# A new start-up order for a layer-norm, attention and routed projection kernel on eight cores

## The chip, the cores and the metric

The kernel runs on the 8 cores of one Trainium2 chip, four cores on each of two dies. The cores work independently of each other. The metric is the device time of the slowest core in microseconds (us).

## The reference

The input x has 4 batches of 2048 tokens with 2048 features. It is normalised without weights, goes through a 16-head attention with a dense output projection, and through a dense layer with a bias and a rank-16 correction chosen by a router among 8 experts; both results are added to x.

```
xn = (x - mean(x)) / sqrt(var(x) + 1e-5)
q, k, v = xn @ Wq.T, xn @ Wk.T, xn @ Wv.T            # 16 heads of 128
attn = softmax(q @ k.T * 128**-0.5) @ v
base = xn @ W_base.T + b_base
e = argmax(softmax(xn @ router_W.T))                  # one of 8 experts
delta = ((xn @ A[e].T) @ Bw[e].T) * 2
out = x + attn @ Wo.T + base + delta
```

## The kernel before

Two cores share a batch: each computes keys and values for all 2048 tokens of its batch and the output for 1024 of them. x comes in 8 tiles of 256 tokens; a tile is two halves of 128 tokens (a half is a "token tile", number t, here called V tile t when its values are computed). One half is one transfer from 32-bit to 16-bit numbers, 512 KB at its destination.

**The first stage (job 0)** normalises x and computes the values of the first four heads from the first value weights, which lie in four parts of 512 KB each (`load_wv(0, part)`); each part holds 4 of the 16 chunks of the contraction. For a tile i the steps are:

- TensorE adds up the features for the mean. For the four halves of tiles 0 and 1 this is `mean_token(t)`, 16 products with 128 columns. From tile 2 on it is `mean_parts(i)`, 16 products with 256 columns on quarters of the array, which VectorE copies out and splits into a rounded part and a rest (`mean_parts` of VectorE, two operations), and then `mean(i)`, two products that add the quarters.
- VectorE copies the mean row out and subtracts it from x in place (`centre_token(t)`, or `centre(i)` for both halves).
- ScalarE squares the centred halves (`square(i, k)`); TensorE adds the squares (`square_parts(i)`), VectorE splits the sums (`square_parts` of VectorE), TensorE adds the quarters (`variance(i)`), and ScalarE makes 1/sqrt from it with Ln and Exp (`rstd(i)`). `by_token(i)` of TensorE turns the row into a column and VectorE copies it to `r_s`.
- TensorE multiplies the centred halves with the value weights: `v_part(t, part)` is 4 products with 512 columns; the four parts of a V tile add up in one bank of the on-chip accumulator (banks 4 to 7 in turn). `v_part` waits for the weights of its part, for the centred half, and from V tile 4 on for the eviction of V tile t-4.
- ScalarE evicts a finished V tile with the row scale (`evict_v(t)`), and SyncE stores it to DRAM (`vs`), 128 KB each.
- VectorE scales x in place (`scale(i)`, after both V tiles of the tile have been computed) and forms the four differences of blocks (`token_sums(i)`) that the later products need.

**Jobs 1 to 7** are key and value projections in 28 units (`project(u)`). A unit computes a matrix product of 2 by 2 blocks with 7 block products instead of 8 (P1, P5, P6, P3, P7, P2, P4; each 8 products with 512 columns or 16 with 256). ScalarE keeps four intermediate results of a unit (`keep(u)`), VectorE makes four output blocks of it (`collect(u)`). Unit 0 and unit 1 need the token sums of tiles 0 to 3 and the weight sums of the first key weights (`key_sums`, `weight_sum` of VectorE); unit 2 needs all token sums. Units 0 and 1 write their output over the staging places of V tiles, so `collect(0)` and `collect(1)` wait for the stores of V tiles 8 to 11 and 12 to 15 (`d_v0`). After the units come one query unit, the attention of 16 heads with the base and query projections filled in between, and the output projection.

**What sets the order.** Every engine runs its own list written out by hand, and semaphores tie the lists together. An engine never passes over an instruction that waits. GpSimd issues all transfers that change the number type, in one queue: x, the value and key weights, and the copies of the output weights (`cast_wo`). Before the change its first entries are, with the halves of x by tile and half:

```
x0a x0b  wv0  x1a x1b  wv1 wv2 wv3  x2a x2b  x3a x3b ... x7a x7b  wk0 wk1 wk2 wk3
```

Behind these, the loads of the second value weights (job 2) wait until the last V tile has been computed (`t_v0` at 16), and write over the first ones. The sums over them are formed by VectorE behind `collect(2)` and are needed by unit 4. The lists of the first stage stand at the end of the functions of each engine: VectorE from `centre_token(0)` on, ScalarE from `square` and `rstd` for tiles 0 and 1 on, TensorE from `mean_token(0)` on. Before the change, TensorE's list runs the first four V tiles part by part, and then for each tile 2 to 7 a fixed pattern: two `v_part`, `mean_parts` of the next tile, two `v_part`, `square_parts`, one `v_part`, `mean` of the next tile, one `v_part`, `variance`, two `v_part`, `by_token`. Unit 0 starts when all of it is done.

Of the kernel before, what the change touches and what calls it, by code (L numbers as in the profile page):

```python
# [19 lines left out]
NC_ = 16  # L20
NX = 8
TW = 256
# [130 lines left out]
def build():  # L153
# [18 lines left out]
    with ExitStack() as top:  # L172
# [322 lines left out]
        def _(e):  # L495
            def load_x(i):
                for k in range(2):
                    e.dma_start(out=xhalf(i, k), in_=x_d[i, k]).then_inc(d_x[2 * i + k], 16)
# [36 lines left out]
            load_x(0)  # L535
            load_wv(0, 0)
            load_x(1)
            for part in range(1, 4):
                load_wv(0, part)
            for i in range(2, NX):  # L540
                load_x(i)
            load_wk(1)
            for job in range(2, 8):
                if job == 2:
                    e.wait_ge(t_v0, 16)
                else:
                    e.wait_ge(t_p, 28 * (job - 2))
# [32 lines left out]
        def _(e):  # L580
# [12 lines left out]

            def centre_token(t):
                e.wait_ge(t_m2, t + 1)
                row = mb_s[:, t * 128:(t + 1) * 128]
                e.tensor_copy(row, bank(1)[:, 0:128]).then_inc(s_mean, 1)
                e.wait_ge(s_mean, t + 1)
                x = chunks(t // 2, t % 2)
                e.tensor_sub(x, x, over_chunks(row)).then_inc(s_cen, 1)  # L600
# [7 lines left out]
            def centre(i):  # L608
                e.wait_ge(t_m2, i + 3)
                e.wait_ge(s_cen, 2 * i - 2)  # L610
                row = mb_s[:, (i % 2) * TW:(i % 2 + 1) * TW]
                e.tensor_copy(row, bank(1)[:, 0:TW]).then_inc(s_mean, 1)
                e.wait_ge(s_mean, i + 3)
                for k in range(2):
                    x = chunks(i, k)
                    e.tensor_sub(x, x, over_chunks(row[:, (1 - k) * 128:(2 - k) * 128])).then_inc(s_cen, 1)  # L616
# [23 lines left out]
            def token_sums(i):  # L640
                e.wait_ge(s_xn, 2 * i + 2)
                e.tensor_sub(xblk("T1", i), xblk("x12", i), xblk("x11", i)).then_inc(s_t, 1)
                if i >= 4:
                    e.wait_ge(s_t, 4 * i + 1)
                e.tensor_sub(xblk("T3", i), xblk("x22", i), xblk("x12", i)).then_inc(s_t, 1)
                e.wait_ge(s_t, 4 * i + 1)
                e.tensor_sub(xblk("T2", i), xblk("x22", i), xblk("T1", i)).then_inc(s_t, 1)
                e.wait_ge(s_t, 4 * i + 3)
                e.tensor_sub(xblk("T4", i), xblk("x21", i), xblk("T2", i)).then_inc(s_t, 1)
# [35 lines left out]
            def key_sums(*which):  # L685

                for p in range(2):
                    e.wait_ge(d_w[1][p], 16)
                for i in which:
                    weight_sum(s_ws, SLOT, 1024, i, 0)  # L690

            centre_token(0)
            centre_token(1)
            centre_token(2)
            square_parts(0)
            centre_token(3)
            by_token(0)
            square_parts(1)
            mean_parts(2)
            centre(2)  # L700
            by_token(1)
            scale(0)
            token_sums(0)
            for i in range(2, 8):
                if i < 7:
                    mean_parts(i + 1)
                if i == 7:
                    key_sums(0, 1, 2)
                square_parts(i)
                if i < 7:  # L710
                    centre(i + 1)
                if i == 7:
                    key_sums(3)
                scale(i - 1)
                by_token(i)
                if i < 5:
                    token_sums(i - 1)
            job_sums(1, 1)
            scale(7)

            def collect(u):

                c = 4 * u
                if u == 0:
                    token_sums(4)
                if u == 1:
                    token_sums(5)
                    token_sums(6)
                    token_sums(7)
                if u < 2:  # L730
                    for i in range(4):
                        e.wait_ge(d_v0[4 * u + i], 32)
                if u >= 2 and u < NU:
# [7 lines left out]
                e.wait_ge(t_p, 7 * u + 4)  # L741
                e.wait_ge(a_s, 4 * u + 3)
                e.tensor_add(out[1], bank(b + 1), snap(u, 2)).then_inc(s_c, 1)  # L743
                e.wait_ge(a_s, 4 * u + 4)
                e.tensor_add(out[3], snap(u, 2), snap(u, 1)).then_inc(s_c, 1)  # L745
                e.wait_ge(t_p, 7 * u + 6)
                e.tensor_add(out[0], bank(b + 2), snap(u, 0)).then_inc(s_c, 1)
                e.wait_ge(t_p, 7 * u + 7)
                e.tensor_copy(out[2], bank(b)).then_inc(s_c, 1)  # L749

            for u in range(NU):
                collect(u)
# [221 lines left out]
        def _(e):  # L974
# [28 lines left out]
            for i in range(2):  # L1003
                square(i, 0)
                square(i, 1)
                rstd(i)
            evict_v(0, 1, 2, 3)
            square(2, 0)
            square(2, 1)
            for i in range(2, 8):  # L1010
                rstd(i)
                if i < 7:
                    square(i + 1, 0)
                    square(i + 1, 1)
# [490 lines left out]
```

## Time and profile before

| | us |
|---|---|
| median of 3 runs | 994.07 |
| lowest, highest | 992.88, 1119.35 |
| the profiled execution's own time | 993.75 |
| its span on the slowest core (core 2) | 990.8 |
| spans of the eight cores | 986.0 to 990.8 |
| TensorE busy | 958.8 (97% of the span) |
| VectorE busy | 552.9 (56%) |
| ScalarE busy | 434.8 (44%) |
| GpSimd busy | 58.6 (6%) |

The span runs from the first to the last instruction of a core; the device time of the same execution is 993.75 us, 2.95 us more than the longest span. Busy time is the time in which an engine had an instruction under way; matmuls are pipelined, so a group of 8 products with 512 columns is listed as 1.9 us long although the next group starts 1.73 to 1.83 us after it. In the page's row of 40 slices TensorE is busy 4 tenths in the first slice (0 to 25 us), 7 tenths in the second, and 9 tenths or more in nearly all of the others. The times at which a stage begins and ends are read from the timelines, and the shares of the whole span say little about them.

### The profile page before, as it was taken

What the parts mean: (1) busy time and instruction counts of PE and PEld (TensorE: products, weight loads), DVE (VectorE), ACT (ScalarE), POOL (GpSimd) and SP (SyncE); (2) the same over time, 40 slices, a digit from 0 to 9 for tenths busy, and PEclk for the clock granted to TensorE, in tenths of its full rate; (3) what the DMA queues carried; (4) which work ended last, traced back from release to release, by engine and by line L of the source; (5) the groups of instructions that cost most, each with busy time, mean ns of one, the idle gap of its engine ahead of it and who ended that gap; (6) DMA issues with size and microseconds to landing.
All of it is one profiled execution on the core that took longest, in us unless ns stands there. A gap on an engine that the chain in (4) does not pass through costs nothing.

```text
span 990.8 us, 16429 instructions; the slowest of 8 cores (986.0 to 990.8 us)
## 1 busy us (share of the span) xinstructions
PE 958.8 (97%) x5300; PEld 498.7 (50%) x5348; DVE 552.9 (56%) x834; ACT 434.8 (44%) x460; POOL 58.6 (6%) x109
## 2 busy tenths in 40 slices
PE   4799999999999999999999999999999999999998
PEld 2344448844884488444444444444444444444443
DVE  2398842424242424233766666667777666776554
ACT  2357212111111111124776677777777767871000
POOL 5000101010101000000000000000000000011000
PEclk9899999999999999999999999999999999999999
DMA  9996828391919191649045362543444364219753
GB/s 133 171 157 116 140 73 132 83 159 55 152 61 165 59 157 58 137 166 180 22 99 157 65 175 60 150 103 109 118 128 118 81 176 107 43 30 278 282 176 126
DMA packets 51937, 122.87 MB, mean 124 GB/s; under 512 B 5296, under 2 KB 15536, under 8 KB 50608
## 3 DMA queue, kind: packets, MB, share of 16 engines
q0 software_dynamic: 16496, 58.86, 35.7%
q1 hardware_dynamic: 30752, 54.58, 16.6%
q10 hardware_dynamic: 4608, 8.39, 2.2%
q8 instruction: 46, 0.75, 0.3%
q14 instruction: 35, 0.29, 0.1%
HBM read 141.86 MB, written 38.80 MB: 182 GB/s over the span
## 4 chain that ended last, share of the span: by engine, by line
PE 84%; DVE 5%; DMA 4%; issue 3%; ACT 2%; POOL 1%; DVEq 0%; ACTq 0%; POOLq 0%
PE P L1232 16%; PE PPJ L1332 16%; PE P L1226 12%; PE P L1369 10%; PE PAV L1383 10%; PE P L1443 5%; PE PAV L1232 4%; DMA x_s<-x 3%; PE PAV L1226 3%; PE PAV L1443 2%; PE PPJ L1443 2%; PE PPJ L1171 1%; ACT st_s L1073 1%; DMA w_s<-wb 1%; DVE x_s L638 1%
## 5 line engine op out<-in xcount | busy, mean ns | idle before, releaser
L1073 ACT ACTIVATE st_s<-P,c_s 128x1024 bf16<-128x1024 f32 x205 | 226.6, 1113 | 86.0 <-PE P L1369 82.9
L1332 PE MATMUL PPJ<-x_s,w_s 128*128 128x512 bf16 x840 | 223.5, 379 | 0.1
L783 DVE TENSOR_TENSOR w_s<-w_s,st_s 128x1024 bf16<-128x1024 bf16 x192 | 132.4, 690 | 72.8 <-ACT st_s L1073 70.2
L1232 PE MATMUL P<-x_s,w_s 128*128 128x512 bf16 x760 | 168.6, 379 | 0.3 <-ACT snap_s L1033 0.3
L1369 PE MATMUL P<-q_s,x_s 128*128 128x512 bf16 x503 | 150.3, 379 | 1.9 <-ACT st_s L1073 1.2
L1332 PEld LDWEIGHTS PPJ<-x_s,w_s 128*128 128x128 bf16 x840 | 82.1, 98 | 99.0
L1232 PEld LDWEIGHTS P<-x_s,w_s 128*128 128x128 bf16 x760 | 74.2, 98 | 89.3 <-issue 0.7
L1226 PE MATMUL P<-w_s,x_s 128*128 128x256 bf16 x1056 | 118.7, 273 | 0.0
L1383 PE MATMUL PAV<-st_s,x_s 128*128 128x512 bf16 x389 | 114.5, 379 | 1.6 <-DVE x_s L788 0.4
L1226 PEld LDWEIGHTS P<-w_s,x_s 128*128 128x128 bf16 x1056 | 103.3, 98 | 12.6
L1369 PEld LDWEIGHTS P<-q_s,x_s 128*128 128x128 bf16 x512 | 49.0, 98 | 64.3 <-issue 9.6
L1026 ACT ACTIVATE snap_s<-P 128x512 f32<-128x512 f32 x29 | 17.3, 597 | 128.4 <-PE P L1232 73.0
L1073 ACT ACTIVATE w_s<-P,c_s 128x1024 bf16<-128x1024 f32 x51 | 56.8, 1113 | 21.3 <-PE P L1369 21.3
L1383 PEld LDWEIGHTS PAV<-st_s,x_s 128*128 128x128 bf16 x410 | 39.8, 98 | 48.9 <-issue 2.0
L1033 ACT ACTIVATE snap_s<-P 128x512 f32<-128x512 f32 x29 | 17.3, 597 | 86.0 <-PE P L1232 43.7
L743 DVE TENSOR_TENSOR st_s<-P,snap_s 128x512 bf16<-128x512 f32 x14 | 9.7, 692 | 68.9 <-PE P L1232 39.1
L745 DVE TENSOR_TENSOR st_s<-snap_s 128x512 bf16<-128x512 f32 x28 | 19.4, 693 | 46.5 <-ACT snap_s L1033 46.5
L1232 PE MATMUL PAV<-x_s,w_s 128*128 128x512 bf16 x192 | 45.4, 379 | 0.0
L743 DVE TENSOR_TENSOR st_s<-PAV,snap_s 128x512 bf16<-128x512 f32 x14 | 9.7, 692 | 61.2 <-PE PAV L1232 31.4
L783 DVE TENSOR_TENSOR w_s<-w_s 128x1024 bf16<-128x1024 bf16 x48 | 33.1, 690 | 18.2 <-ACT w_s L1073 17.4
L1171 PE MATMUL PAV<-w_s,x_s 128*128 128x512 bf16 x128 | 33.6, 406 | 4.0 <-DVE x_s L616 2.2
L749 DVE CAST st_s<-P 128x512 bf16<-128x512 f32 x28 | 19.4, 692 | 28.9 <-PE P L1232 16.2
(162 smaller groups left out, 942.8 us busy)
## 6 DMA issues: line engine op xcount, KB each, us to landing
x_s<-x POOLq DMA_DIRECT2D x16, 512.0 KB, 39.3
w_s<-wv POOLq DMA_DIRECT2D x16, 512.0 KB, 14.4
w_s<-wk POOLq DMA_DIRECT2D x16, 512.0 KB, 14.4
ks<-st_s SPq DMA_DIRECT2D x32, 256.0 KB, 3.8
w_s<-wq POOLq DMA_DIRECT2D x16, 512.0 KB, 7.2
x_s<-ks SPq DMA_DIRECT2D x16, 512.0 KB, 3.8
x_s<-vs SPq DMA_DIRECT2D x8, 1024.0 KB, 6.3
w_s<-wb POOLq DMA_DIRECT2D x16, 512.0 KB, 8.8
```

The source lines that it names most:

```text
L743: e.tensor_add(out[1], bank(b + 1), snap(u, 2)).then_inc(s_c, 1)
L745: e.tensor_add(out[3], snap(u, 2), snap(u, 1)).then_inc(s_c, 1)
L749: e.tensor_copy(out[2], bank(b)).then_inc(s_c, 1)
L783: e.tensor_add(sumbuf(h), sumbuf(h), pbuf(g)).then_inc(s_coll, 1)
L1073: e.activation(pbuf(g), PS[turn(h, t) % 2][:], AF.Exp, bias=c_s[:, 0:1], scale=SCALE).then_inc(a_turn, 1)
L1171: last = e.matmul(out, lhsT=xtok(c, t // 2, t % 2), rhs=w0[:, :, c * 256:(c + 1) * 256], start=(c == 0), stop=(c == NC_ - 1))
L1226: last = e.matmul(out[:, i * 256:(i + 1) * 256], lhsT=x[:, c * 128:(c + 1) * 128], rhs=w[:, c * 256:(c + 1) * 256], start=(first and i == ...
L1232: last = e.matmul(four(out), lhsT=w[:, c * 128:(c + 1) * 128], rhs=xgroup(OF_X[name], g, c), start=(first and c == 0), stop=(c == 7), skip ...
L1332: last = e.matmul(four(bank(b)), lhsT=w[:, c * 128:(c + 1) * 128], rhs=xgroup(OF_X[name], 0, c), start=(c == 0 and name in ("P1", "P5", "P ...
L1369: last = e.matmul(PS[turn(h, t) % 2][:, s * 512:(s + 1) * 512], lhsT=kbuf(h)[:, t * 128:(t + 1) * 128], rhs=qbuf(h)[:, s * 512:(s + 1) * 512],
L1383: last = e.matmul(PAV[:, s * 512:(s + 1) * 512], lhsT=vtile(h, t), rhs=pbuf(g)[:, s * 512:(s + 1) * 512], start=(t == 0), stop=(t == 15))
L1443: last = e.matmul(ybank(idx, k), lhsT=oblk(idx, OF_W[name])[:, c * 128:(c + 1) * 128], rhs=oin(OF_X[name], c), start=(c == 0 and name in ( ...
```

## The change

Nothing is added to or taken from the arithmetic. The order of instructions is changed on four engines, and one wait is added.

- GpSimd's queue begins `x0a wv0 wv1 x0b wv2 wv3 x1a x1b x2a ...`; the order from x2a on is the same as before.
- The loads of job 2 wait, besides the last V tile's product, for the landing of the stores of V tiles 12 to 15 (`d_v0[4]` to `d_v0[7]` at 32).
- Copying the mean row and subtracting it become separate entries (`token_row`, `mean_row`, and `centre(i, k)` by halves), `token_sums(i, ...)` can be called by single differences, `key_sums(q, ...)` by key block and single sum, `keep` and `collect` of unit 0 by single steps, and `project(0, ...)` by single block products.
- TensorE's, VectorE's and ScalarE's lists up to unit 0 are written out anew. On TensorE the statistics of tiles 6 and 7 (`square_parts(7)`, `variance(6)`, `by_token(6)`, `variance(7)`, `by_token(7)`) now stand between the block products of unit 0. On ScalarE the evictions of V tiles 12 to 15 stand among the steps of `keep(0)`. On VectorE the token sums of tiles 4 to 7 are no longer placed in front of `collect(0)` and `collect(1)`.

```diff
@@ gpsimd
-            load_x(0)
+            load_x(0, 0)
             load_wv(0, 0)
-            load_x(1)
-            for part in range(1, 4):
-                load_wv(0, part)
-            for i in range(2, NX):
-                load_x(i)
+            load_wv(0, 1)
+            load_x(0, 1)
+            load_wv(0, 2)
+            load_wv(0, 3)
+            for i in range(1, NX):
+                load_x(i, 0, 1)
             load_wk(1)
             for job in range(2, 8):
                 if job == 2:
                     e.wait_ge(t_v0, 16)
+                    for i in range(4, 8):
+                        e.wait_ge(d_v0[i], 32)
@@ vector
+            token_row(0)
+            centre_token(0)
+            token_row(1)
+            centre_token(1)
+            square_parts(0)
+            token_row(2)
+            centre_token(2)
+            scale(0)
+            token_row(3)
+            token_sums(0, 0)
+            centre_token(3)
+            token_sums(0, 1)
+            by_token(0)
+            token_sums(0, 2, 3)
+            mean_parts(2)
+            square_parts(1)
+            mean_row(2)
+            centre(2, 0)
+            centre(2, 1)
+            scale(1)
+            by_token(1)
+            mean_parts(3)
+            token_sums(1, 0, 1)
+            mean_row(3)
+            square_parts(2)
+            centre(3, 0)
...
+            by_token(4)
+            scale(4)
+            mean_row(7)
+            by_token(5)
+            centre(7, 0)
+            scale(5)
+            centre(7, 1)
+            token_sums(3, 3)
+            key_sums(0, 0, 1)
+            token_sums(4, 0)
+            key_sums(0, 2)
+            token_sums(4, 1)
+            key_sums(0, 3)
...
+            by_token(6)
+            scale(6)
+            collect(0, 0)
+            scale(7)
+            by_token(7)
+            token_sums(6, 0)
+            collect(0, 1)
...
+            collect(0, 3)
+            token_sums(6, 3)
+            token_sums(7, 0, 1, 2, 3)
@@ scalar
+            square(0, 0)
+            square(0, 1)
+            rstd(0)
+            square(1, 0)
+            square(1, 1)
+            evict_v(0, 1)
+            rstd(1)
+            square(2, 0)
+            square(2, 1)
...
+            rstd(5)
+            evict_v(9, 10, 11)
+            square(7, 0)
+            square(7, 1)
+            keep(0, 0, 1)
+            rstd(6)
+            keep(0, 2)
+            evict_v(12, 13)
+            rstd(7)
+            keep(0, 3)
+            evict_v(14, 15)
@@ tensor
+            mean_token(0)
+            v_part(0, 0, 1)
+            mean_token(1)
+            v_part(0, 2)
+            v_part(1, 0, 1, 2)
+            v_part(0, 3)
+            square_parts(0)
+            v_part(1, 3)
+            mean_token(2)
+            variance(0)
+            by_token(0)
+            v_part(2, 0)
+            mean_token(3)
+            v_part(2, 1, 2, 3)
+            v_part(3, 0, 1)
+            mean_parts(2)
+            square_parts(1)
+            v_part(3, 2)
+            mean(2)
+            v_part(3, 3)
+            variance(1)
+            v_part(4, 0)
+            by_token(1)
+            v_part(4, 1)
+            v_part(5, 0)
+            mean_parts(3)
+            v_part(5, 1)
+            v_part(4, 2)
+            mean(3)
+            square_parts(2)
...
+            v_part(11, 3)
+            mean(7)
+            variance(5)
+            square_parts(6)
+            v_part(12, 0)
+            by_token(5)
...
+            v_part(15, 3)
+            project(0, 0)
+            square_parts(7)
+            project(0, 1)
+            variance(6)
+            project(0, 2)
+            by_token(6)
+            project(0, 3)
+            variance(7)
+            project(0, 4)
+            by_token(7)
+            project(0, 5, 6)
```

## Rows read from the trace of the kernel before

**Rows 1.** Spans and granted clock of the cores.
```profile
core 0: 986.4 us, clock 1.000
core 1: 989.4 us, clock 1.000
core 2: 990.8 us, clock 0.997
```

**Rows 2.** Waits of TensorE, core 2, 0 to 160: waiter, releaser, total, times, longest.
```profile
PE P L1112 <- DMA x_s<-x: 10.5, 2, 9.3
PE P L1123 <- DMA x_s<-x: 2.3, 1, 2.3
PE PAV L1171 <- DVE x_s L616: 2.2, 1, 2.2
```

**Rows 3.** Stretches, core 2: length, busy us of each engine, granted clock, DMA share, GB/s.
```profile
39.37:46.07 6.70, 4.48 (x28) 1.58 (x29) 2.79 (x5) 0.00 (x0) 0.00 (x0) 0.75 1.04 180
46.07:56.95 10.88, 10.53 (x71) 4.42 (x71) 9.88 (x15) 6.59 (x7) 0.00 (x0) 0.84 1.01 159
```

**Rows 4.** Timeline of TensorE, core 2: start, us, what, idle before in brackets.
```profile
15.95 3.57 PE L1171 MATMUL PAV<-w_s,x_s 128*128 128x512 bf16 x8 [1.76 <-DVE x_s L600]
...
39.37 0.62 PE L1123 MATMUL P<-x_s,mean_s 128*32 128x256 bf16 x16 [2.33 <-DMA x_s<-x]
...
46.07 2.59 PE L1171 MATMUL PAV<-w_s,x_s 128*128 128x512 bf16 x8 [2.22 <-DVE x_s L616]
...
58.78 0.62 PE L1123 MATMUL P<-x_s,mean_s 128*32 128x256 bf16 x16
59.33 1.90 PE L1171 MATMUL PPJ<-w_s,x_s 128*128 128x512 bf16 x8
...
63.22 0.27 PE L1131 MATMUL P<-q_s,comb_s 128*128 128x256 bf16 x1 [0.26 <-DVE q_s L606]
...
64.31 0.38 PE L1150 MATMUL P<-q_s,comb_s 128*128 128x256 bf16 x2
64.53 1.89 PE L1171 MATMUL PPJ<-w_s,x_s 128*128 128x512 bf16 x8
...
68.31 0.62 PE L1123 MATMUL P<-x_s,mean_s 128*32 128x256 bf16 x16
...
102.57 13.99 PE L1232 MATMUL P<-x_s,w_s 128*128 128x512 bf16 x64
```

**Rows 5.** The same timeline for core 0.
```profile
37.44 0.62 PE L1123 MATMUL P<-x_s,mean_s 128*32 128x256 bf16 x16 [0.41 <-DMA x_s<-x]
...
42.57 1.89 PE L1171 MATMUL PAV<-w_s,x_s 128*128 128x512 bf16 x8 [2.22 <-DVE x_s L616]
...
99.06 13.99 PE L1232 MATMUL P<-x_s,w_s 128*128 128x512 bf16 x64
```

**Rows 6.** Timeline of VectorE, core 2.
```profile
44.02 0.42 DVE L612 CAST q_s<-P 128x256 bf16<-128x256 f32 x1 [2.97 <-PE P L1131]
44.55 2.36 DVE L616 TENSOR_TENSOR x_s<-x_s,q_s 128x2048 bf16<-128x2048 bf16 x2
...
54.25 0.42 DVE L612 CAST q_s<-P 128x256 bf16<-128x256 f32 x1
...
63.85 0.41 DVE L612 CAST q_s<-P 128x256 bf16<-128x256 f32 x1
```

**Rows 7.** GpSimd's DMA queue up to 20 us, then up to 36 us: packets, MB, share.
```profile
q0 software_dynamic: 788, 2.44, 86.0%
...
q0 software_dynamic: 1921, 5.18, 94.5%
```

**Rows 8.** Timeline of GpSimd, core 2.
```profile
103.07 2.80 POOL L503 DMA_DIRECT2D w_s<-wv  x4 [87.95 <-PE PPJ L1171]
```

**Rows 9.** DMA issues, core 2, 103 to 140: KB each, median us to landing.
```profile
w_s<-wv POOLq DMA_DIRECT2D x4, 512.0 KB, 12.5
...
vs<-st_s SPq DMA_DIRECT2D x2, 128.0 KB, 9.7
```

More of the change, by code:

```diff
@@ L495, in _, with load_x @@
         def _(e):
-            def load_x(i):
-                for k in range(2):
+            def load_x(i, *halves):
+                for k in halves:
                     e.dma_start(out=xhalf(i, k), in_=x_d[i, k]).then_inc(d_x[2 * i + k], 16)
@@ new lines, in _ @@
+            scale(1)
[5 more added lines that the diff above has]
+            centre(3, 0)
+            token_sums(1, 2)
+            centre(3, 1)
+            token_sums(1, 3)
+            mean_parts(4)
+            by_token(2)
+            scale(2)
+            square_parts(3)
+            mean_row(4)
+            token_sums(2, 0)
+            centre(4, 0)
+            token_sums(2, 1)
+            by_token(3)
@@ new lines, in _ @@
+            centre(4, 1)
+            mean_parts(5)
+            token_sums(2, 2)
+            scale(3)
+            mean_row(5)
+            square_parts(4)
+            centre(5, 0)
+            token_sums(2, 3)
+            mean_parts(6)
+            centre(5, 1)
+            token_sums(3, 0)
+            mean_row(6)
+            token_sums(3, 1)
+            centre(6, 0)
+            token_sums(3, 2)
+            centre(6, 1)
+            square_parts(5)
+            mean_parts(7)
+            by_token(4)
@@ L1036, in _ @@
+            square(7, 1)
[6 more added lines that the diff above has]
+            evict_v(14, 15)
+            for u in range(1, NU):
                 keep(u)
@@ new lines, in _ @@
+            v_part(3, 3)
[9 more added lines that the diff above has]
+            square_parts(2)
+            v_part(5, 2)
+            v_part(4, 3)
+            variance(2)
+            v_part(5, 3)
+            v_part(6, 0)
+            by_token(2)
+            mean_parts(4)
+            v_part(6, 1)
+            v_part(7, 0)
@@ new lines, in _ @@
+            mean(4)
+            v_part(7, 1)
+            square_parts(3)
+            v_part(6, 2)
+            v_part(7, 2)
+            variance(3)
+            v_part(6, 3)
+            mean_parts(5)
+            by_token(3)
+            v_part(7, 3)
+            v_part(8, 0, 1)
+            v_part(9, 0)
+            mean(5)
+            v_part(9, 1)
+            v_part(8, 2)
+            square_parts(4)
+            v_part(8, 3)
+            v_part(9, 2)
+            variance(4)
+            mean_parts(6)
@@ new lines, in _ @@
+            v_part(10, 0)
+            by_token(4)
+            v_part(10, 1)
+            mean(6)
+            v_part(10, 2)
+            v_part(11, 0)
+            v_part(9, 3)
+            v_part(11, 1)
+            square_parts(5)
+            v_part(11, 2)
+            mean_parts(7)
+            v_part(10, 3)
+            v_part(11, 3)
+            mean(7)
+            variance(5)
+            square_parts(6)
+            v_part(12, 0)
+            by_token(5)
+            v_part(12, 1)
+            v_part(13, 0)
```

313 lines of the change are left out of this document (137 added, 176 removed).

## The prediction

> **What bounds the kernel now.** I read the cores first, then TensorE's waits, then the timelines of the first 103 us. The profiled execution took 993.75 us, 0.32 below the median of 994.07; its longest span is 990.8 us, so 2.95 us lie around the span, and the sum below is made against it. The slowest core is not slow everywhere: unit 0 starts at 102.57 us on core 2 and at 99.06 us on core 0 [rows 4, 5], and 3.5 of the 4.4 us between their spans [rows 1] are there already. From the start of unit 0 to the end core 2 takes 888.2 us and core 0 takes 887.3. TensorE is nearly dense there, and the change leaves that part alone but for a few items in unit 0.
>
> The first 103 us hold TensorE's avoidable idle time: it waits for halves of x (10.5 us in two waits, then 2.3) and for the centring of tile 2 (2.2) [rows 2]. There are two phases. Up to about 46 us DMA leads: the second half of tile 2 (x2b) lands at 39.37 on core 2 and 37.44 on core 0, and V tile 4 begins 6.70 and 5.13 us later, at 46.07 and 42.57 [rows 4, 5]. After that two engines are close together: TensorE's pattern for a tile takes 9.53 us (58.78 to 68.31) [rows 4] and VectorE's takes 9.60 us (54.25 to 63.85) [rows 6]. So the time is bounded by the landing of x2b, the chain behind it, and the work of both engines from there to unit 0.
>
> **The loads.** x2b stays the tenth transfer, so its landing stays. The queue moved 2.44 MB up to 20 us and 5.18 MB up to 36 us [rows 7], 3.06 us for each transfer of 0.524 MB. By bytes, places 4 to 8 are through at about 18, 21, 24, 27 and 30 us, and place 10 at 36.4, which landed 3.0 us after its bytes. So x0b is there by 19 to 21, x1a by 30, x1b by 33. x1a and x1b move back three places, 9 us, and both value parts wv0 and wv1 are there for V tile 0. The price is nothing if V tiles 0 to 3 are done, all but the last two parts, when x2b lands. From x1a at 30 on, the mean, its row and the first centring take about 1.0 + 0.5 + 1.2, to 32.7; then VectorE has `scale(0)` (estimated as one centring of two halves, 2.4) [rows 6], a row (0.5), a difference (about 0.7) and the centring of x1b (1.2), to 37.5; two parts of 0.87 follow, to 39.2. That is 0.2 us ahead of x2b: just covered, and with landings that lag less than 3 us covered by 2. If the cover is gone, the excess goes straight to unit 0.
>
> **The chain behind x2b.** `mean_parts` takes 0.55 (58.78 to 59.33) [rows 4]; VectorE's split 0.53 + 0.42 = 0.95; the squares' split of tile 1, now ahead of the row, another 0.95; the row 0.53; the first half of the centring 1.18 [rows 6]; two hand-overs about 0.1 each. The sum is 4.4 us, in place of 6.70 and 5.13: V tile 4 starts at 43.8 on core 2 and 41.8 on core 0. It needs one centred half, where VectorE's list before gave both halves in one entry. The items taken out (`by_token(1)`, the remaining parts) lie beside it.
>
> **TensorE from V tile 4 to unit 0.** 64 products are listed as 13.99 us and 8 as 1.89, so one costs (13.99 - 1.89) / 56 = 0.216 us, a part 0.865 [rows 4]. Twelve V tiles: 12 x 16 x 0.216 = 41.5. `mean_parts` of tiles 3 to 7 and `square_parts` of 2 to 6: 10 x 0.55 = 5.5. `mean` and `variance`, nine of them: 9 x 0.22 = 2.0 (64.31 to 64.53). Five `by_token`, two products each, at most as much: 1.0. Changing between quarter products and full ones: the pattern of 9.53 holds 6.92 + 1.10 + 0.44 + 0.22 = 8.7, the wait at 63.22 of 0.26 [rows 4] and the part of `mean` stretched by it (as much again), which leaves 0.35 a tile, 2.1 in all. Together 52.1 us, if nothing waits. Unit 0 then starts at 95.9 on core 2. The statistics now inside it (one `square_parts` 0.55, two `variance` 0.44, two `by_token` 0.4, changes 0.4) add 1.8, so it counts as a start at 97.7 against 102.57: a gain of 4.9 us. Core 0: 41.8 + 52.1 + 1.8 = 95.7 against 99.06, 3.4 us.
>
> **VectorE beside it.** From 40.0 (x2b and `mean_parts`) to the last centring it has 6 splits of the mean and 5 of the squares at 0.95, 6 rows at 0.53, 12 half-centrings at 1.18, 5 scalings at 2.4 (taken as a centring), 5 columns at about 0.15, and 11 differences at about 0.65: 10.5 + 3.2 + 14.2 + 12.0 + 0.8 + 7.2 = 47.9, to 87.9. The first part of V tile 15 stands seven parts ahead of unit 0, at 95.9 - 6.1 = 89.8. The cover is 1.9 us in 48. The last four key sums with three differences (4.6) end at 92.5, 3.4 ahead of unit 0. What made this fit is that scaling and differences of tile 0 move into VectorE's idle time ahead of x2b, 5 us, and those of tiles 4 to 7 behind. This is the thinnest cover of the plan.
>
> **ScalarE and the added wait.** The evictions of V tiles 14 and 15 now follow the last `keep` of unit 0, at about 106 us, and end at about 107. Their stores took 9.7 us to land beside the loads [rows 9]; so job 2's loads go out at 111 to 117 instead of 103.07 [rows 8]. Behind the waiting instruction GpSimd has those four loads, a weight copy, and job 3's loads, due far later. With 2.8 us for issuing and 12.5 for landing [rows 8, 9] the values are there by about 132. Unit 4 starts at 97.7 + 4 x 12.1 = 146, its four sums take about 5 us, so they are due by 141: 9 us of cover, no cost; and the stores are freed of the loads' traffic, which only helps `collect(1)`.
>
> **Sum.** Core 2: 990.8 - 4.9 = 985.9. Core 0: 983.0. Core 1, at 989.4 [rows 1], with core 0's gain: 986.0. The slowest is about 986.0, and with 2.95 around it **989.0 us**, 4.8 below the profiled execution and 5.1 below the median.
>
> **Rivals.**
> *The low clock.* In the first 20 us 8 products take 3.57 us instead of 1.90 [rows 4], which is 1.2 instead of 2.4 GHz; and core 2 fell again after it had sat idle for 2.33 us ahead of x2b: granted clock 0.75 and 0.84 in the stretches from 39.37 and 46.07, about 3.4 us at half speed in each [rows 3]. The new order leaves idle gaps of 1 to 2.5 us ahead of x0b, wv2, x1a and the centrings. One such low stretch of 6.8 us costs up to 3.4 us, with part of it hidden in idle time: 991 to 992.5, chance 0.20. Sitting beside this: the Trainium skill, "TensorE: Matmul & The Clock Gate", Part 1, states that the throttled state is the default and that activity releases it; by that rule the scattered start-up would run more of its products at the half rate, and the time would come out at the rival's 991 to 992.5 rather than at mine. The trace agrees as far as core 2's fall goes.
> *The other side: three low stretches* between x0b and V tile 4. 3 x 3.4 = 10.2 us more work, some 4 of them hidden in idle time, so V tile 4 starts 6.2 late, and the gain of 4.9 turns into a loss of 1.3: 995. It decides where over about 9 us are added ahead of V tile 4. For it speaks the low start of this trace, against it that the clock came back by itself within the first dense group. Chance 0.07.
> *VectorE becomes the bound.* If each of some 30 hand-overs costs it 0.2 us, it comes 6 - 1.9 = 4.1 us late: 993. A loss of 2 to 3 gives 990 to 991. For it speaks the 9.60 against 9.53. Chance 0.17.
> *More than forecast.* No core falls to the low clock and all behave as core 0, with covers as drawn, and the change-overs shrink: 984.5 to 986.5. Chance 0.12.
> *The order does not matter:* x2b's place is unchanged, and both engines stay at 9.5 us a tile; then only the shorter chain counts, 1 to 3 us: 991 to 993. Chance 0.07.
> The forecast, 986.5 to 990.5, holds the remaining 0.37.
>
> The range goes from 985.0 to 994.0; outside are the third case's far end, the slower case and the best corner. A measurement tells 2%, some 20 us, from no change. Nothing in these cases reaches it: faster by over 2% 0.01, within 2% 0.98, slower by over 2% 0.01.
>
> **What would show it.** Right: x2b lands as before, V tile 4 starts 4.4 us after it, unit 0 at about 96 on the slowest core, with no wait of TensorE over 0.5 us between; unit 2 starts at about 122 instead of 127; GpSimd's loads go out at 111 to 117 and nobody waits for them. Wrong: products of 512 columns at 0.43 us between 20 and 50 us, TensorE waiting for VectorE's centrings at V tiles 8 to 15, or for the key sums; or a later part that moves by itself, which would need a cause outside this account.

## The result and the profile after

The changed kernel takes 990.79 us (median of 11 runs, 989.41 to 992.53), the kernel before 993.27 beside it. The ratio is 0.9973, 95% interval 0.9965 to 0.9981: 2.7 us faster, between 1.9 and 3.5. In some executions of either kernel the cores of one die show a lower granted clock and take longer; ratios and medians of spans leave those out, and where cores 0 to 3 were slowed in all or nearly all executions (experiments 9 to 12), only cores 4 to 7 are compared. The profiled execution took 989.85 us.

The spans of four of its cores:

```profile
core 0: 983.3 us, clock 1.000
core 1: 986.7 us, clock 1.000
core 2: 986.9 us, clock 0.999
...
core 5: 987.9 us, clock 1.000
```

Cores 0, 1 and 2 gained 3.1, 2.7 and 3.9 us against [rows 1]. The slowest is now core 5. TensorE's timeline of core 2, the slowest core before, by start, duration, product and idle time in front:

```profile
23.14 6.07 PE L1268 MATMUL PAV<-w_s,x_s 128*128 128x512 bf16 x20 [1.64 <-DMA w_s<-wv]
...
39.66 0.62 PE L1218 MATMUL P<-x_s,mean_s 128*32 128x256 bf16 x16
...
44.50 1.02 PE L1268 MATMUL PAV<-w_s,x_s 128*128 128x512 bf16 x4 [1.52 <-DVE x_s L621]
...
95.58 1.89 PE L1288 MATMUL P<-x_s,w_s 128*128 128x512 bf16 x8
...
449.43 1.91 PE L1444 MATMUL PPJ<-x_s,w_s 128*32 128x512 bf16 x32
```

V tile 4 starts at 44.50 where it started at 46.07 [rows 4], and unit 0 at 95.58 instead of 102.57. The last row is the first product behind the query unit; it stood at 455.29 us before. Core 0 in the same view:

```profile
38.52 0.62 PE L1218 MATMUL P<-x_s,mean_s 128*32 128x256 bf16 x16
...
43.36 1.02 PE L1268 MATMUL PAV<-w_s,x_s 128*128 128x512 bf16 x4 [1.52 <-DVE x_s L621]
...
94.44 1.89 PE L1288 MATMUL P<-x_s,w_s 128*128 128x512 bf16 x8
...
448.29 1.91 PE L1444 MATMUL PPJ<-x_s,w_s 128*32 128x512 bf16 x32
```

Up to that product core 0 gained 3.5 us (451.79 before) and core 2 gained 5.9 us. At the end of their spans 3.1 and 3.9 us are left. So the start-up paid about what the sum said, and part of it was given back behind it. Two views tell where. VectorE's waits for transfers on core 2, 500 to 980 us, by total, times and longest:

```profile
DVE w_s L665 <- DMA w_s<-wb: 4.1, 4, 1.3
DVE w_s L939 <- DMA w_s<-wc: 0.3, 1, 0.3
```

The same view of the kernel before:

```profile
DVE w_s L654 <- DMA w_s<-wb: 1.3, 1, 1.3
```

Before, then, core 2 waited 1.3 us for the base weights (`wb`) in that stretch. Core 0 has no such wait in either kernel. From the first product behind the query unit to the end core 2 now takes 537.5 us (535.5 before) and core 0 takes 535.0 (534.6). VectorE waits for the base weights in order to form their sums, the sum of the attention's weights stands behind them in its list, and TensorE's row sums wait for that. TensorE's own wait behind VectorE's product there (`DVE w_s`), on core 2 and then on core 0 of the changed kernel:

```profile
PE P L1550 <- DVE w_s L859: 2.8, 4, 1.3
...
PE P L1550 <- DVE w_s L859: 0.8, 1, 0.8
```

That is 2.0 of the 2.5 us by which core 2 is longer behind that product.

The second view is the spans of all 11 runs. In each of the 44 pairs of neighbours (cores 0 and 1, 2 and 3, and so on) one core is 2.4 to 5.4 us longer than the other, 3.3 in the median; which one changes from run to run. The medians are 983.6 and 987.0. The control below (experiment 6) has both kernels on one chip: before 986.75 and 990.3, changed 983.9 and 987.15. Both members gained about 3 us, and the 3.3 to 3.6 between them stayed.

GpSimd's added wait, on core 5: the loads of job 2, and the landing of the V stores from the page of DMA issues between 95 and 150 us (KB each, median us to landing):

```profile
112.76 2.80 POOL L503 DMA_DIRECT2D w_s<-wv  x4 [97.67 <-DMA vs<-st_s]
```

```profile
vs<-st_s SPq DMA_DIRECT2D x4, 128.0 KB, 2.3
```

Over the cores the loads go out at 110.4 to 112.8 us. On core 2 it is 111.92, 8.9 us later than before [rows 8]. The four last stores land in 2.3 us (2.0 on core 2), where the two issued beside the loads took 9.7 before [rows 9].

### The profile page after: what moved, and what is told of

It is laid out like the page before. It is cut to its first block, busy times and chain, and to the rows that moved or that the text cites. A ratio compares the mean times of both kernels' runs of the same rounds, so it can differ in the third digit from the quotient of the medians.

```text
span 987.2 us, 16448 instructions; the slowest of 8 cores (983.1 to 987.9 us)
## 1 busy us (share of the span) xinstructions
PE 956.8 (97%) x5300; PEld 498.4 (50%) x5348; DVE 551.4 (56%) x834; ACT 435.4 (44%) x460; POOL 58.7 (6%) x109
## 3 DMA queue, kind: packets, MB, share of 16 engines
q0 software_dynamic: 16496, 58.86, 37.8%
## 4 chain that ended last, share of the span: by engine, by line
PE 90%; DMA 3%; ACT 2%; issue 2%; DVE 2%; POOL 0%; DVEq 0%; ACTq 0%; POOLq 0%
PE P L1288 17%; PE PPJ L1491 15%; PE P L1282 12%; PE P L1528 10%; PE PAV L1542 10%; PE P L1602 5%; PE PAV L1288 4%; PE PAV L1282 3%; PE PAV L1268 3%; PE PPJ L1268 3%; PE PAV L1602 2%; PE PPJ L1602 2%; ACT st_s L1168 2%; DMA x_s<-x 1%; DMA w_s<-wb 1%
## 5 line engine op out<-in xcount | busy, mean ns | idle before, releaser
L1091 ACT ACTIVATE snap_s<-P 128x512 f32<-128x512 f32 x102 | 60.9, 597 | 265.8 <-PE P L1288 146.6
L1168 ACT ACTIVATE w_s<-P,c_s 128x1024 bf16<-128x1024 f32 x51 | 56.8, 1113 | 21.3 <-PE P L1528 20.9
L1282 PE MATMUL PAV<-w_s,x_s 128*128 128x256 bf16 x288 | 34.4, 273 | 0.0
```

The lines of the kernel that those rows point to most:

```text
L1091: e.activation(snap(u, min(j, 2)), bank(b + (0, 1, 0, 0)[j]), AF.Copy).then_inc(a_s, 1)
L1168: e.activation(pbuf(g), PS[turn(h, t) % 2][:], AF.Exp, bias=c_s[:, 0:1], scale=SCALE).then_inc(a_turn, 1)
L1282: last = e.matmul(out[:, i * 256:(i + 1) * 256], lhsT=x[:, c * 128:(c + 1) * 128], rhs=w[:, c * 256:(c + 1) * 256], start=(first and i == ...
```

## The experiments

**1. Without the added wait.**

```diff
                 if job == 2:
                     e.wait_ge(t_v0, 16)
-                    for i in range(4, 8):
-                        e.wait_ge(d_v0[i], 32)
```

> The changed kernel without the added wait for the stores of V tiles 12 to 15, so that job 2's loads go out as soon as the last V tile is computed. Theory (the wait costs and gives nothing, since the loads are due some 9 us later than they land and the first collect of unit 1 has time): ratio 0.997, the same as the changed kernel, 989.9 to 990.8 us; the stores land later (about 10 us instead of 4 to 5), nobody on TensorE waits. Rival (the stores, slowed by the loads, hold up VectorE at collect(1) and so unit 2): a wait of VectorE for the store of some us at unit 1, unit 2 later, 991 to 993 us.

Measured: 999.4 us, ratio 1.0042 (1.0026 to 1.0058). The rival was right, and the loss was larger than its 991 to 993. The issues on core 1, 95 to 150 us:

```profile
w_s<-wv POOLq DMA_DIRECT2D x4, 512.0 KB, 12.3
...
vs<-st_s SPq DMA_DIRECT2D x4, 128.0 KB, 16.1
```

VectorE on core 0 reaches `collect(1)` and waits for a store:

```profile
123.65 0.69 DVE L719 TENSOR_TENSOR st_s<-PAV,snap_s 128x512 bf16<-128x512 f32 x1 [9.15 <-DMA vs<-st_s]
```

and TensorE, whose last block product of unit 1 waits for ScalarE's copy, which waits for that output block:

```profile
125.18 17.76 PE L1286 MATMUL P<-x_s,w_s 128*128 128x512 bf16 x72 [5.80 <-ACT snap_s L1089]
```

The new lists evict V tiles 12 to 15 among the steps of unit 0, so their stores go out at 103 to 110 us. Without the wait the loads are issued at 96, right behind the last V tile, and 3.15 MB of loads and the weight copy are in front of the stores until about 122 us. A store of 128 KB then takes 16.1 us in place of 2.3. The Trainium skill, "DMA: Bandwidth & Descriptors", section "Issuing engines are not separate DMA queues", states that transfers issued from different engines run on the same 16 DMA engines and interleave; by that rule SyncE's stores share with GpSimd's loads whichever queue they are in, and the 16.1 against 2.3 us agree.

Core 0 reaches the first product behind the query unit at 457.07 instead of 448.29. Of these 8.8 us, 0.8 were lost ahead of unit 0, which started at 95.20 instead of 94.44; the added wait is worth 8.0 us on this core, more than the whole gain of the change. The stall of 5.8 us is only the larger part of it: behind it the 72 products take 17.76 us where they took 15.70 without a stall, and the granted clock reads 0.83 in the stretch from 118 to 125 us and 0.88 from 125 to 143, against 1.00 ahead of it.

**2. The wait alone in the kernel before.** The same two lines added to the old kernel.

> The kernel before with the added wait of job 2's loads alone. Theory (the wait is only worth something where the last stores are issued behind the loads, as the new lists do; before, the stores of V tiles 14 and 15 go out 2 us behind the loads and land with 9 us of cover): ratio 1.000, loads out at 108 to 112 us, no wait of VectorE for stores at unit 1 and none of TensorE for job 2's sums. Rival (the wait carries part of the gain by itself): ratio 0.998 or less.

Measured: 993.14 us, ratio 0.9993 (0.9983 to 1.0003). The loads went out at 103.7 to 107.2 us, earlier than expected, with no wait of VectorE or TensorE for them. So the wait repairs what the new lists would break, and no gain of its own is seen.

**3. The new queue with the old lists.**

```diff
-            load_x(0)
+            load_x(0, 0)
             load_wv(0, 0)
-            load_x(1)
-            for part in range(1, 4):
-                load_wv(0, part)
-            for i in range(2, NX):
-                load_x(i)
+            load_wv(0, 1)
+            load_x(0, 1)
+            load_wv(0, 2)
+            load_wv(0, 3)
+            for i in range(1, NX):
+                load_x(i, 0, 1)
```

> The kernel before with GpSimd's new order of loads alone, all other lists as before. Theory (queue and lists only work together): TensorE's old list asks for x1a after two value parts; x1a lands at 29 instead of 19, so V tile 4 starts at 48 to 50 us instead of 42.6 to 46, unit 0 at 104 to 106, device time 996 to 999. Rival (the queue alone carries the gain): V tile 4 at 43 to 44, device time 990 to 991.

Measured, one execution: 1006.86 us. TensorE on core 2:

```profile
18.49 1.86 PE L1113 MATMUL P<-x_s,mean_s 128*128 128x128 bf16 x16 [8.04 <-DMA x_s<-x]
...
27.55 1.87 PE L1113 MATMUL P<-x_s,mean_s 128*128 128x128 bf16 x16 [3.46 <-DMA x_s<-x]
...
50.87 3.16 PE L1172 MATMUL PAV<-w_s,x_s 128*128 128x512 bf16 x8 [2.18 <-DVE x_s L617]
```

The waits shown are for x0b and x1a. V tile 4 starts at 50.9 on this core and at up to 56.8 on the others, unit 0 at 107 to 113 us. The direction was as expected and the loss was larger: against the kernel before, unit 0 is 9 to 14 us late on seven cores and 4.8 us on core 2, where the kernel before was itself late; V tile 4 runs in part at the lower clock there (8 products in 3.16 us instead of 1.89 [rows 5]).

**4. The new lists with the old queue.** The reverse edit in the changed kernel.

> The changed kernel with the old order of loads. Theory: TensorE's new list asks for the second value part before x0b; that part lands at about 25 to 26 instead of 16, the 14 parts behind it need 18 to 20 us, V tile 4 starts at 48 to 51 us and unit 0 at 99 to 102, device time 994 to 998. Rival (the lists from tile 2 on carry the whole gain and the first 40 us have slack): V tile 4 at 43 to 45, device time 990 to 991.

Measured, one execution: 996.2 us, inside the range of the theory. Core 2:

```profile
24.61 1.87 PE L1267 MATMUL PAV<-w_s,x_s 128*128 128x512 bf16 x4 [7.18 <-DMA w_s<-wv]
...
48.97 1.02 PE L1267 MATMUL PAV<-w_s,x_s 128*128 128x512 bf16 x4 [1.52 <-DVE x_s L620]
```

TensorE waits 7.2 us for the second value part, V tile 4 starts at 49.0, and unit 0 at 100 to 102 on all cores. So neither half of the change carries the gain alone. Against the 994.78 us of the kernel before on that chip the new queue alone loses 12.1 us. The new lists alone lose 1.4, which one execution does not show to be a loss: the kernel before had executions of up to 996.01 us there. The dense stage keeps its 51.1 us behind a late start (48.97 to 100.05).

**5. The x rows of the base projection later.** Theory and rival of the give-back. In SyncE's list, in the changed kernel:

```diff
-                if kind == "B" and n < 6 and k == 6:
-                    for c in (C11, C22, C12, C21):
-                        load_res(n + 1, c)
+                if kind == "Q" and n >= 2 and k == 1:
+                    e.wait_ge(t_fill, i + 1)
+                    for c in (C11, C22, C12, C21):
+                        load_res(n - 1, c)
```

> The changed kernel with one edit far behind the change: the four loads of the next x rows for the base projection, which go out together with the next base weights, go out some 8 us later (after the second block product of the query block), still some 19 us ahead of their use. Theory (the lagging core of each pair loses 2.5 to 3 us in the attention because the base weights land late while both cores of a pair move data at the same moment, so the gain of the start is partly given back there): VectorE's waits for the base weights (3.2 to 4.6 us in sum on four cores) go to under 1, query block to end is 535 us on all cores, the slowest span falls by about 2.5, device time 987 to 988.5, ratio 0.994 to 0.995. Rival (the 2.5 to 3 us come from the pair itself, whatever is loaded when): the same 535 against 537.5 us, device time 989.9 to 990.8.

Measured: 990.61 us, ratio 0.9959 (0.9945 to 0.9973), not clear of the changed kernel's. The x rows still went out 7 us into the load of the base weights, and core 1 still waited:

```profile
DVE w_s L666 <- DMA w_s<-wb: 3.7, 2, 2.2
```

The edit did part of its work all the same. On the other cores these waits are 1.9 us or less, and neighbours end 2.4 us apart in the median.

**6. The control,** the changed kernel unedited beside the next three.

> The changed kernel unedited, beside the three others on one chip, as their yardstick. Expected: ratio 0.997 to the kernel before, V tile 4 at 43 to 45 us, one core of each pair of neighbours (0 and 1, 2 and 3, ...) some 3 us longer than the other, with 3 to 4.5 us of waits of VectorE for base weights on it.

Measured: 990.96 us, ratio 0.9966 (0.9953 to 0.9978). V tile 4 started at 43.9 to 46.1 us. Waits for base weights on cores 1 and 2:

```profile
DVE w_s L666 <- DMA w_s<-wb: 3.5, 4, 1.8
...
DVE w_s L666 <- DMA w_s<-wb: 3.4, 2, 2.5
```

**7. Later still,** with `k == 3` in the edit of experiment 5.

> The changed kernel with the loads of the next x rows held until after the fourth block product of the query block (about 16 us behind the issue of the base weights, about 11 ahead of their use), so that none of them lies in the window of the base weights' load; in the run before they still went out 6 to 8 us into it. Theory (traffic of the own core in that window is what makes the base weights late on the lagging core): VectorE's waits for base weights under 1 us on every core, query block to end 535 us everywhere, 1.5 to 2.5 us faster than the control. Rival (it is the neighbour's load of the same weights at the same moment): waits of 1.5 to 3 us stay on one core of each pair, and the time stays within 1 us of the control.

Measured: 989.54 us, ratio 0.9955 (0.9941 to 0.9969). The waits for base weights are gone on six cores; core 3 has 1.1 us of them and core 4 has 2.6. What is left on cores 1 and 2 are waits at the output weights (`wc`), and on cores 3, 4, 5 and 7 these are 1.4 to 1.7 us, where the control has them on two cores (1.7 and 0.6):

```profile
DVE w_s L940 <- DMA w_s<-wc: 1.1, 1, 1.1
...
DVE w_s L940 <- DMA w_s<-wc: 0.3, 1, 0.3
```

The longer core of a pair has a median of 986.1 us against the control's 987.15, the shorter one 983.85 against 983.9, and the slowest core 986.55 against 988.9. So the own core's x rows in the window of the base weights are part of what sets neighbours apart. They are not all of it: 2.25 us stay between the two medians, which were 3.25 apart in the control. The intervals of the two ratios overlap, so the device time alone does not show the gain; the waits and the spans do.

**8. TensorE kept busy in its first waits.** Small products on constants, in a bank that is not in use.

```diff
+            def spin(n):
+                for _ in range(n):
+                    e.matmul(bank(7)[:, 0:128], lhsT=mean_s[:], rhs=ones_s[:], start=True, stop=True)
+
+            spin(60)
             mean_token(0)
-            v_part(0, 0, 1)
+            spin(24)
+            v_part(0, 0)
+            spin(12)
+            v_part(0, 1)
+            spin(12)
             mean_token(1)
+            spin(36)
```

> The changed kernel with small products on constants, into a bank that is not yet in use, on TensorE in the waits up to V tile 1 (60 ahead of the first mean, 24, 12, 12 and 36 behind). Theory (the products of V tiles 0 and 1 still run at 1.2 GHz, TensorE is late by about 1 us when x2b lands, and that is why V tile 4 starts later than forecast): the group of 20 products of V tile 0 and 1 takes 4.5 us instead of 6 to 7, the mean of tile 2 starts when x2b lands, 0.5 to 1.5 us earlier, unit 0 as much earlier, time 0.5 to 1.5 us below the control. Rival (x2b bounds it and the clock is hidden): the group is faster but V tile 4 and the time stay the same.

Measured: 989.81 us, ratio 0.9957 (0.9943 to 0.9971), 1.1 us below the control with overlapping intervals. Core 1:

```profile
22.85 4.48 PE L1268 MATMUL PAV<-w_s,x_s 128*128 128x512 bf16 x20
```

The group of 20 takes 4.48 us, 0.216 us a product; in the changed kernel it took 6.07 on core 2 and 6.0 to 7.3 on seven cores. There the group holds products of two lengths. Core 2 of the changed kernel, from 23.2 to 25.8 us and from 26.8 to 29 us (length of one in ns: shortest, median, longest; then first and last start):

```profile
L1268 PE MATMUL PAV<-w_s,x_s x7: 585/631/631, 23.1 to 25.7; 128*128 128x512 bf16 x7
...
L1268 PE MATMUL PAV<-w_s,x_s x12: 379/379/380, 26.5 to 28.8; 128*128 128x512 bf16 x12
```

The first seven start 0.427 us apart, the later ones 0.216: the two levels of the clock, 1.2 and 2.4 GHz. The column of the granted clock reads 1.00 in this stretch, so here the level is read from the products. With small products in front of them, all 20 run at the upper level. This agrees with the Trainium skill, "TensorE: Matmul & The Clock Gate", Part 1, where activity of the engine releases the half rate. On five cores the mean of tile 2 now waits for x2b itself (0.2 to 0.9 us), which in the changed kernel only core 7 did. V tile 4 starts at 43.9 us in the mean of the cores, 0.8 before the control. The small products were not free everywhere. On cores 4 and 7 the last 36 of them ran partly at the lower clock and held up the group of 20 by about 2 us, though the weights that it needs had landed at 22.9. Core 4:

```profile
22.20 3.28 PE L1323 MATMUL PPJ<-ones_s,mean_s 128*128 128x128 bf16 x36
25.31 4.48 PE L1268 MATMUL PAV<-w_s,x_s 128*128 128x512 bf16 x20
```

On the other six cores the group started within 0.6 us of that landing.

**9. The statistics of tiles 6 and 7 ahead of unit 0.**

```diff
             v_part(15, 3)
-            project(0, 0)
-            square_parts(7)
-            project(0, 1)
             variance(6)
-            project(0, 2)
+            square_parts(7)
             by_token(6)
-            project(0, 3)
             variance(7)
-            project(0, 4)
             by_token(7)
-            project(0, 5, 6)
+            for k in range(7):
+                project(0, k)
```

ScalarE's list has `rstd(6)`, `evict_v(12, 13)` and `rstd(7)` ahead of `keep(0)` to match.

> The changed kernel with the statistics of tiles 6 and 7 (one square sum, two variances, two columns) ahead of unit 0's block products instead of between them, and ScalarE's list to match. Theory (between the products their hand-overs to ScalarE and VectorE are hidden; ahead of them TensorE waits for each Ln and Exp, about 1.1 us, and for VectorE's splits, 0.9, a few times): TensorE idles 3 to 6 us between V tile 15 and the first block product, unit 0 starts 5 to 8 us later, its end 3.5 to 6 later, device time 993.5 to 996.5. Rival (the waits are short, since the inputs are long there): the end of unit 0 within 1 us of the changed kernel, device time 989.9 to 991.

Measured on cores 4 to 7: their slowest core has a median of 995.2 us, against 990.1 for the kernel before on the same chip and 987.5 for the changed kernel on another. TensorE on core 5:

```profile
97.31 0.18 PE L1253 MATMUL P<-ones_s,q_s 1*128 1x1 bf16 x2 [0.82 <-ACT q_s L1067]
100.32 0.59 PE L1245 MATMUL P<-q_s,comb_s 128*128 128x256 bf16 x2 [2.83 <-DVE r_s L633]
102.59 0.19 PE L1253 MATMUL P<-ones_s,q_s 1*128 1x1 bf16 x2 [1.69 <-ACT q_s L1067]
102.83 9.55 PE L1288 MATMUL P<-x_s,w_s 128*128 128x512 bf16 x37
```

Three waits of 5.3 us in sum. From V tile 4 to the first product behind the query unit this core takes 412.2 us, against 404.9 on core 0 of the changed kernel: 7.3 us. The rest beyond the waits is mostly a fall of the clock: the granted clock reads 0.79 from 92 to 104 us and 0.92 from 104 to 115, and the first 64 products of unit 0 take 15.37 us instead of 13.99 [rows 4]. Putting these items between the block products is worth that, more than the 3.5 to 6 expected.

**10. More work for VectorE.** Ahead of the second half-centring of tiles 2 to 7:

```diff
+            def extra(j):
+                e.wait_ge(s_xn, 2)
+                e.reduce_max(scr_s[:, j:j + 1], xblk("x12", 0)[:, 0:640], axis=AX.X).then_inc(s_scr, 1)
```

> The changed kernel with one more VectorE operation of 0.7 us (a maximum over 640 columns that nobody reads) ahead of the second half-centring of each of tiles 2 to 7, 4.1 us in all. Theory of the prediction (VectorE's cover is 1.9 us in 48): unit 0 starts about 2 us later, with waits of TensorE for centrings at tiles 5 to 7. Rival (VectorE has more slack than the sum gave, as it sat idle 2.6 us in the changed kernel's stretch from 46 to 86): unit 0 less than 0.5 us later.

Measured, on core 5:

```profile
L736 DVE TENSOR_REDUCE scr_s<-x_s x6: 806/810/812, 43.8 to 87.2; 128x1 f32<-128x640 bf16 x6
```

Six operations of 0.81, 4.9 us in all. From V tile 4 to unit 0 the cores take 52.0 us (44.17 to 96.13 on core 5) instead of 51.1: 0.9 us later. Of the 4.9 us added, 4.0 were covered, so VectorE had about 4 us of cover, not 1.9. Nearer to the rival. TensorE has no wait for VectorE in the waits view of that stretch; where the 0.9 us arise is not shown.

**11. Experiments 7 and 8 together.**

> Both edits that helped, together: the late x rows and the small products in the first waits of TensorE. Theory (they act in different stages and on different causes): V tile 4 at 43 to 45 us, no wait for base weights over 1 us on most cores, 1.5 to 3 us below the changed kernel, device time 988 to 989, ratio 0.9945. Rival (the gain of the start is again given back behind, where the neighbours meet over the output weights): ratio 0.9955, no better than either alone.

Measured on cores 4 to 7, eight executions: the slowest of them has a median of 985.0 us, the kernel before 990.1 on the same chip. Shorter and longer core of a pair: 982.5 and 984.25, against 986.4 and 989.9. That is 3.9 and 5.65 us. The difference between neighbours shrinks from 3.5 to 1.75 us. Cores 5 and 7 wait for no base weights, core 6 for 0.9 us and core 4 for 2.2. Against the kernel before, the slowest of these cores gains 5.1 us, where on the same four cores of another chip the control gained 2.9, experiment 7 gained 4.5 and experiment 8 gained 3.7. Added up, the two edits would give 5.3, so they add up. By this measure it is the fastest kernel tried.

**12. The chain behind x2b shortened.** On top of experiment 11, VectorE:

```diff
             mean_parts(2)
-            square_parts(1)
             mean_row(2)
             centre(2, 0)
+            square_parts(1)
             centre(2, 1)
```

and TensorE takes `v_part(4, 0)` ahead of `variance(1)`, and `v_part(4, 1)` ahead of `by_token(1)`.

> The kernel of the run before with the chain behind x2b shortened: VectorE copies the mean row of tile 2 and centres its first half ahead of the squares' split of tile 1, and TensorE takes the first part of V tile 4 ahead of that variance. Theory (the chain from the mean of tile 2 to V tile 4, 4.8 us in every run, sets the start of the dense stage): V tile 4 starts 0.9 us earlier behind it (3.9), and unit 0 as much, device time 0.5 to 0.9 below the run before. Rival (the later variance costs it back at tile 1's scaling or the first columns): unit 0 at the same time.

The slowest of cores 4 to 7 has a median of 985.7 us, 0.7 above experiment 11; the single executions overlap (984.5 to 986.8 against 983.9 to 986.5). Core 7:

```profile
42.50 1.02 PE L1269 MATMUL PAV<-w_s,x_s 128*128 128x512 bf16 x4 [1.32 <-DVE x_s L622]
...
45.12 0.18 PE L1254 MATMUL P<-ones_s,q_s 1*128 1x1 bf16 x2 [0.51 <-ACT q_s L1068]
45.51 1.02 PE L1269 MATMUL PAV<-w_s,x_s 128*128 128x512 bf16 x4 [0.21 <-issue]
```

The chain from the mean of tile 2 to V tile 4 takes 4.42 us instead of 4.83, not 3.9; and V tile 4 to unit 0 takes 52.1 instead of 51.1, with TensorE now waiting 0.5 us for the late column of tile 1. The rival was right: the 0.4 us is more than paid back.

## Why the prediction came out as it did

**The sign and the place** were right: x2b's landing unchanged (37.8 us in the mean of the cores in both kernels, as issue plus time to landing), a dense stage without waits, unit 0 at about 96 on the slowest cores, the loads of job 2 out at 110.4 to 112.8. The size was not: 4.8 us against a measured 2.7 (1.9 to 3.5). That the time still came near the 989.0 us of the forecast is partly luck. The slowest span was to be 986.0 and was 987.9 in the profiled execution; but the device time lay only 1.95 us above that span, not the 2.95 carried over, which hid 1.0 of the 1.9. Over the 11 executions this term is anything from 1.8 to 3.2. And the profiled execution that the sum started from, 993.75, was 0.5 above the median of 11. The sum also took in cores 0 to 2 only; the slowest core afterwards was core 5.

**The loads and the chain.** V tile 4 was forecast at 41.8 and 43.8 us and started at 43.4 and 44.5. The step that failed is the cover: V tiles 0 to 3 were to be done, all but two parts, when x2b lands. They were not. In the mean of the eight cores the mean of tile 2 started 1.5 us behind the landing of x2b, where it had followed within 0.2 us before. On core 0 x2b landed 30.2 us behind its issue at 7.15, at 37.3, and the mean of tile 2 started at 38.5:

```profile
x_s<-x POOLq DMA_DIRECT2D x1, 512.0 KB, 30.2
```

The prediction followed VectorE from x1a on, and what was late was TensorE: on core 2 it has no wait from 23.14 to 39.66 but 1.3 us for ScalarE and 0.2 for VectorE, and the group of 20 products took 6.07 us. Experiment 8 shows how much of that is the clock: with the small products the delay behind x2b falls to 0.5 us, from 1.9 in its control. That is the mechanism of the rival with the low clock, in a mild form of some 1.4 us. The chain itself took 4.83 us against 4.4. Its two terms that were put too small are a gap of 0.28 us ahead of the mean row and the step from the centring's start to the product, 1.48 us where 1.18 and a hand-over of 0.1 were put.

**TensorE from V tile 4 to unit 0** took 51.1 us against 52.1. A `by_token` takes 0.14 us (45.46 to 45.59 on core 2) where up to 0.2 was put, and what is then left for the change-overs is about 1.4 us, not 2.1. The statistics inside unit 0 made it 1.1 longer against 1.8 (352.7 us from unit 0 to the first product behind the query unit on core 0 before, 353.9 after). These errors cancel those of the start, which is luck: 3.4 forecast and 3.5 measured on core 0 at that product. On core 2 it was 4.9 and 5.9.

**VectorE's cover** was put at 1.9 us and measured at about 4. It never became the bound.

**The part left alone** is the step that failed in the sum. The prediction carried 888.2 and 887.3 us from unit 0 to the end unchanged. In both kernels one core of each pair ends some 3.3 us behind its neighbour. Before, core 2 had lost 3.5 us at the start and waited only 1.3 us for base weights; after the change it is no longer late at the start and waits 4.1. Core 6 shows the same (late by 2.8 against its neighbour and 1.0 of waits before; 4.6 of waits after), and core 1, on time before, waited 3.8 then and 4.2 now. The forecast took core 2's late start to be a loss of its own that the change would remove. What is lost at the start and what is lost in the attention turned out to stand in for one another: the gain to forecast was that of both members of a pair, 3 us. So the term that was mis-sized is the 888.2 us of core 2: less the 1.1 us of statistics, it became 890.2.

The traces of all the kernels say when this happens. Among 48 pairs of neighbours (the cores left out above are left out here), the core that starts the first product behind the query unit later is the one that ends later in 47. With the x rows in their old place, 20 pairs were at most 1.0 us apart at that product and ended 2.75 to 4.5 apart. Six pairs were already 2.8 to 5.0 us apart there, and ended at most 0.9 further apart. So a small lag grows to about 3 us, and a lag that is already that large hardly grows.

**The added wait** was costed at nothing, with 9 us of cover and as something that "only helps `collect(1)`". That it costs nothing came out so: the waits view shows none of TensorE between 50 and 445 us on core 2. That the gain hangs on it was missed: the lists move four stores behind the loads, and I costed the stores' landing from a row in which they went out beside the loads, not from what it would be with the loads at 96. Experiment 1 puts it at 8.0 us on core 0.

Open: why neighbours settle 3 us apart. Traffic of the own core in the window of the base weights is one part, as experiment 7 shows. That the other part is the neighbour's load of the same weights fits the pairs above, in which the later core loses, but is only argued; nothing that shifts one neighbour against the other on purpose was tried.

## What to carry to other kernels

A gain on the core that happens to be late at one stage is not a gain of the chip: look at the spans of all cores over many executions, and forecast from the gain of the cores that were on time. An order of loads and the lists that consume them are one change: here neither gained anything alone, and the queue alone lost 12 us. When a store is moved behind a large load, it is priced by the traffic that will be in front of it, and a wait on the loading queue can be worth more than the reordering that made it necessary.

## What the runs showed of the hardware

A store of 128 KB landed in 2.3 us in a quiet stretch and in 16.1 us with 3.15 MB of loads and a copy from another queue in front of it. After a stall of 5.8 us TensorE did not only lose the stall: its clock fell, and the next 72 products took 2.1 us longer. Small products on constants in the first waits of TensorE brought the group of 20 products from 0.30 to 0.36 us each down to 0.22, on seven of eight cores; on two cores they also held that group up by about 2 us. In the 44 pairs of neighbouring cores of the changed kernel none ended closer than 2.4 us; with the extra loads out of the window of the base weights the difference of the two medians fell from 3.25 to 2.25 us.
